# Products of zeros in TensorE's waits, and one shared product in another bank

### What is the reference?

```python
h = tok_ref(x, W_main, W_sx, W_sy, ...)            # (16, 196, 128), patch projections, layer norm
h = concatenate([h, txt], axis=1)                  # (16, 324, 128)
h = h + attn_ref(layernorm(h))                     # q, k, v; q*sigmoid(q); decay; 8 heads; relu
h = h + ffn_ref(layernorm(h))
# ffn_ref: top-1 of 8 experts; silu(x @ w1[e]) * (x @ w3[e]) @ w2[e]
#          + gelu(x @ sw1) @ sw2                   # the shared expert
```

### Which lines change?

A tile `idle` of 128x128 zeros is made by VectorE at the start. `turn_over` multiplies it by itself a given number of times into part of an accumulator bank that nobody reads at the time. It is called once before TensorE waits for the patch weights (26 products), before the token products of images 0, 1 and 2 (20, 24, 22) and before the rows of images 0, 1 and 15 are turned (20, 5, 8). In `turn_xin` the wait for `xin_done` moves behind the other waits and the fillers. The shared products `hidden(0, 1)` and `hidden(0, 2)` swap banks, with the waits that go with them: `hidden(0, 1)` now waits for the first gelu, `hidden(0, 2)` for the slot table.

```diff
+        idle = sb("idle", [P, P])
...
-            return shared_ps[q % 2] if c == 0 else quad[:, q, :]
+            return shared_ps[q // 2 if q < 3 else 0] if c == 0 else quad[:, q, :]
...
+        TURNS_AHEAD_OF_WEIGHTS = 26
+        TURNS_AHEAD_OF_TOKENS = {0: 20, 1: 24, 2: 22}
+        TURNS_AHEAD_OF_ROWS = {0: 20, 1: 5, 15: 8}
...
+            def turn_over(into, n):
+
+                for _ in range(n):
+                    nc.tensor.matmul(into, idle[:, :], idle[:, :], start=True, stop=True)
...
             def tokens(i):
...
+                if i in TURNS_AHEAD_OF_TOKENS:
+                    turn_over(quad[:, 1, 0:P], TURNS_AHEAD_OF_TOKENS[i])
                 pe.wait_ge(s["grid_done"], i + 1)
...
             def turn_xin(i):
 
-                pe.wait_ge(s["xin_done"], i + 1)
-
                 if i >= 4:
                     pe.wait_ge(s["nt_copied"], i - 3)
                 elif i > 0:
                     pe.wait_ge(s["xt_copied"], i)
                 if i == 3:
                     pe.wait_ge(s["mixed_s"], TILES)
+                if i in TURNS_AHEAD_OF_ROWS:
+                    turn_over(quad[:, 1, 0:P] if i < 2 else xt_ps[:, 0:P], TURNS_AHEAD_OF_ROWS[i])
+                pe.wait_ge(s["xin_done"], i + 1)
...
+            pe.wait_ge(s["idle_made"], 1)
+            turn_over(quad[:, 1, 0:P], TURNS_AHEAD_OF_WEIGHTS)
             pe.wait_ge(s["w_in"], 16)
             run_images(step, 0, STEPS)
...
-                elif c == 0 and q == 1:
+                elif c == 0 and q == 2:
                     pe.wait_ge(s["pos_done"], 1)
                 elif c == 0:
-                    pe.wait_ge(s["gelu_done"], q - 1)
+                    pe.wait_ge(s["gelu_done"], 1 if q == 1 else 2)
...
+            nc.vector.memset(idle[:, :], 0.0).then_inc(s["idle_made"], 1)
             nc.vector.memset(warm[:, :], 0.0).then_inc(s["warm_made"], 1)
```

More of the change, by code:

```diff
@@ L282, in build @@
         down_ps = [quad[:, 2, 0:P], quad[:, 3, 0:P]]
-        names = """const_in const_late txt_late warm_made par_in w_in qkvw_in txt_in expert_in shared_in
+        names = """const_in const_late txt_late warm_made idle_made par_in w_in qkvw_in txt_in expert_in shared_in
             pad_made pad_written rows_tail grid_init
```

### What does the profiler show before the change?

The page is one execution under the profiler, slowest core; times in us unless marked ns, Lnnn a source line. Parts: engine busy times, 40 slices in busy tenths (PEclk is TensorE's granted clock), DMA queues, the critical chain, the costliest instruction groups (busy, mean ns, idle before and its releaser), DMA issues. The chain is left out here.

```text
span 472.2 us, 13300 instructions
## 1 busy us (share of the span) xinstructions
PE 427.0 (90%) x4174; PEld 331.8 (70%) x4175; DVE 267.7 (57%) x905; ACT 229.9 (49%) x562; POOL 292.1 (62%) x346
## 2 busy tenths in 40 slices
PE   3578899999999999998899999999999999999990
PEld 2455556666666665654446766778999999999990
DVE  1237999999999699999855551101333333333330
ACT  2445667777777477775453433243323332233320
POOL 4347656667676566676433667731777777776771
PEclk9668999999999799999779999999999999999996
DMA  8941002323333032111102329433787888888830
GB/s 299 351 142 55 20 11 76 103 78 103 103 82 101 18 98 74 52 30 52 52 16 55 107 83 297 129 87 80 233 263 239 275 249 264 252 259 246 262 102 0
DMA packets 48502, 63.76 MB, mean 135 GB/s; under 512 B 6278, under 2 KB 37512, under 8 KB 48322
## 3 DMA queue, kind: packets, MB, share of 16 engines
q1 hardware_dynamic: 43778, 54.32, 38.0%
q0 software_dynamic: 4384, 8.06, 5.5%
q10 hardware_dynamic: 288, 0.70, 0.4%
HBM read 49.11 MB, written 12.27 MB: 130 GB/s over the span
## 5 line engine op out<-in xcount | busy, mean ns | idle before, releaser
L664 POOL DMA_INDIRECT out<-work,token_buf x48 | 48.9, 1019 | 22.3 <-issue 19.8
L655 POOL DMA_INDIRECT work<-base_rows,token_buf x48 | 49.0, 1022 | 17.0 <-issue 13.5
L1532 DVE TENSOR_TENSOR work<-quad,const_sb 98x784 f32<-98x784 f32 (+1 forms) x48 | 50.5, 1052 | 7.6 <-PE quad L1083 7.4
L994 PE MATMUL bank<-x_sb,patch_w_sb 128*128 128x196 f32 x180 | 49.2, 375 | 6.1 <-DMA patch_w_sb<-in_patch_w 6.1
L1430 PE MATMUL quad<-w_sb,x_sb 128*128 x384 | 50.8, 275 | 0.0
L1413 PE MATMUL bank<-row_t,w_sb 128*128 128x128 f32 x384 | 50.8, 275 | 0.0
L607 POOL DMA_INDIRECT sorted_rows<-packed,slot_of x41 | 40.0, 976 | 16.0 <-issue 12.4
L1430 PEld LDWEIGHTS quad<-w_sb,x_sb 128*128 128x128 f32 x384 | 46.7, 192 | 0.2 <-issue 0.2
L1413 PEld LDWEIGHTS bank<-row_t,w_sb 128*128 128x128 f32 x384 | 46.7, 192 | 0.0
L952 ACT ACTIVATE row_t<-bank 128x128 f32<-128x128 f32 x48 | 13.3, 278 | 68.0 <-PE bank L1400 68.0
L1037 PE MATMUL bank<-qkv_w_sb,xin_t 128*128 128x384 f32 x96 | 43.6, 539 | 2.6 <-ACT xin_t L780 1.4
(11 more groups left out here) (154 smaller groups left out, 938.1 us busy)
## 6 DMA issues: line engine op xcount, KB each, us to landing
w_sb<-in_w SPq DMA_DIRECT2D x48, 512.0 KB
x_sb<-in_x SPq DMA_DIRECT2D x15, 588.0 KB, 4.3
token_buf<-sorted_rows SPq DMA_DIRECT2D x48, 66.0 KB
rows<-base_rows SPq DMA_DIRECT2D x10, 256.0 KB, 4.4
base_rows<-rows SPq DMA_DIRECT2D x10, 256.0 KB, 3.6
w_sb<-in_w SPq DMA_DIRECT2D x1, 2048.0 KB, 9.2
base_rows<-rows SPq DMA_DIRECT2D x16, 98.0 KB
base_rows<-rows SPq DMA_DIRECT2D x16, 64.0 KB
```

What stands on the lines that cost most here:

```text
L655: nc.gpsimd.indirect_dma_start(out=base_c[:, off % 4, :], out_offset=None, in_=base_rows, in_offset=bass.IndirectOffsetOnAxis(ap=id_of(off ...
L664: nc.gpsimd.indirect_dma_start(out=out_rows, out_offset=bass.IndirectOffsetOnAxis(ap=id_of(off), axis=0), in_=fin_c[:, off % 4, :], in_off ...
L994: mm = nc.tensor.matmul(patch_ps(i), patch_w_sb[:, k, :], x_sb[:, i % 3, k, :], start=(k == 0), stop=(k == KC - 1))
L1532: nc.vector.tensor_tensor(probs[0:w, t % 2, :, 0:w].rearrange("p (r e) n -> p r e n", e=2), score_ps(t), const("causal")[0:w, 0:w].unsquee ...
```

### What were the times without the change?

| what | value |
|---|---|
| time, median of 3 executions | 479.81 us (472.6 to 480.39) |
| the profiled execution's own time | 474.09 us |
| its span | 472.2 us |
| TensorE products, busy | 427.0 us (90%) |
| VectorE / ScalarE / GpSimd, busy | 267.7 / 229.9 / 292.1 us |
| mean granted TensorE clock | 0.951 |

### What did the forecast say?

VectorE, busy 10.89 of 12 us, was taken to bound the steady part, so the start's delay stays. Sum: 474.09 + 3 (late start) - 1 (tail) = about 476 us; range 470 to 483 us.

### Faster or slower?

Run time went up by 2.3%.

The changed kernel takes 484.99 us (median of 4 executions, 484.7 to 487.63) against 476.63 us for the kernel before (4 executions): a ratio of 1.0234, 95% interval 1.0152 to 1.0315. It is slower; whether by more than 2% the interval leaves open. The profiled execution took 485.18 us with a span of 482.8 us, 10.6 us longer than the span before.

A forecast was written before the change was run, and what follows sets the result against it.

The forecast's parts named there:

- The rounds stay as they are, and the delay is carried unchanged through the steady part: Steady part: VectorE is busy 10.89 of 12 us, so the some 3 us delay of the first images is not won back.
- The first images about 3 us late: Start: fillers on TensorE's in-order queue outlast their waits; first images some 3 us late when the steady part begins.
- 0.6 us at the patch products: Start: 26 fillers end 2.4 us after the weights land; patch products need about 2.0 instead of 3.77 us, leaving +0.6.
- four overruns of some 2 us: Start: the following 20, 24, 20 and 22 fillers each last some 2 us longer than the wait they sit in.
- 2.5 and 1.5 to 2 us: Start: the low-clock stretch from 22.18 to 33.83 shortens by about 2.5 us, the one behind it by 1.5 to 2.
- what the faster clock gives back behind the second row turn: Start: the stretch behind 33.83, after the one from 22.18, shortens by 1.5 to 2 us.
- A gain of 1 us in the tail: Tail: the shared product in another bank skips its 1.87 us slot-table wait; the score product still waits for VectorE's mask; 1 us gained.
- The strongest way to the other side: Fillers hold full clock from the first microsecond, overrun little: some 5 us at start, 1.5 more in tail; about 467 us.

### Why was the prediction wrong?

The kernel became slower, 1.0234 of the time before (1.0152 to 1.0315), for two reasons. Fillers that outlast their waits make the first images 5.4 us late, and one moved wait, through a stall of one VectorE step beside GpSimd, lengthens the rounds of the pipeline (one image each) from 13.03 to 13.88 us, 6.2 us in all (net of the 3.2 us that the kernel before lost to a round at a low clock). The forecast was about 476 us with a range of 470 to 483; 484.99 us lies outside. From the 474.09 us that the forecast started at, the late start alone would have stayed inside (474.09 + 5.4 - 1 = about 478.5 us); the longer rounds took it out.

- **The rounds stay as they are, and the delay is carried unchanged through the steady part.** This step failed. The forecast took the rounds as they were, since VectorE bounds them, and asked only whether a late start is won back. It gave the wait that the diff moves behind the others no term at all. In the kernel before, the weights of the row turn are loaded at 100.81, 0.06 us after ScalarE has finished the rows (99.49 + 1.26 = 100.75); with the rows waited for last it is 0.12 us (107.40 + 1.26 = 108.66 to 108.78). Why the load starts later behind that order is not shown; that it does is: 0.05 us with the order put back, 0.12 us with the wait moved alone. The 0.06 us passes down TensorE's queue to the product that turns the mixed rows back, for which VectorE's residual addition waits, and a short VectorE step of the key norm behind it (`guess`, 24 columns) then starts 0.05 us after a GpSimd operation instead of 0.01 us. It takes 1.45 us instead of 0.18, in front of the rotation of the queries and keys. With the order of the two waits put back, the changed kernel had rounds of 13.03 us and took 479.16 us; with the wait moved alone, the kernel before had rounds of 13.88 us and took 481.83 us; with the step issued one place earlier on VectorE, and the wait and all the fillers left in place, the changed kernel had rounds of 13.02 us and took 479.89 us. So the stalled step is the way by which the wait lengthens the rounds. Issuing the step behind the rotation did not help (13.60 us a round, 485.87 us): there two steps stalled in turn, 0.79 and 0.56 us.
- **The first images about 3 us late.** The direction was right, the size was not: 5.4 us. The terms named (0.6 us at the patch products, four overruns of some 2 us, less 2.5 and 1.5 to 2 us) add up to 4.1 to 4.6 us and not to 3, so part of the miss is in the sum. That fillers would outlast their waits was seen, with good numbers (forecast 4.4, 5.3, 4.4 and 4.9 us, measured 4.63, 5.52, 4.68 and 5.07). The mis-sized term is what the faster clock gives back behind the second row turn: 1.5 to 2 us were forecast. That turn was 5.9 us late (35.39 to 41.32), the fourth image 5.4 us, so 0.5 us came back; TensorE finished its products sooner and then waited for ScalarE and VectorE. With the wait order put back and fewer fillers (12, 9, 9, 10 and 17 where the change has 26, 20, 24, 22 and 20) the fourth image came at 42.72 us instead of 51.97, and the kernel took 7.9 us less.
- **A gain of 1 us in the tail.** The profiles differ by 1.0 us there, but not by the mechanism named; that the number fits is luck. The shared product in the other bank no longer waits 1.87 us for the slot table; it waits 2.81 us for the gelu of the first shared product, which stands behind a table load on ScalarE. These are the timeline's lines after, of ScalarE and TensorE:

```profile
245.29 1.28 ACT L875 ACT_TABLE_LOAD   x1
246.58 0.60 ACT L875 ACTIVATE x_sb<-bank 128x512 f32<-128x512 f32 x1
...
247.23 1.77 PE L1244 MATMUL bank<-normed_t_all,sw_sb 128*128 128x512 f32 x2 [2.81 <-ACT x_sb L875]
```

It begins 28.5 us after the last token products (218.74), as before (207.11 to 235.55, 28.4 us): the swap did not bring it forward. What is shorter lies behind it: that product and the next shared one took 1.77 and 1.19 us, against 2.07 and 2.05 before, where the clock stayed low longer (the granted clock reads 0.53 from 239.0 to 241.5 us there, 0.84 from 250.5 to 252.0 us after). The kernel with the same swap and the wait order put back, where they took 2.07 and 2.08 us, has a tail of 265.3 us against 265.1 before, and the kernel before with the wait moved alone, which has no swap, one of 264.3 us. The swap was not run alone.
- **The strongest way to the other side** was that the whole low-clock start comes back, some 5 us. With the fewer fillers, 3.9 us of it did come back at the fourth image; with the counts of the change none did.

The page "SBUF — State Buffer" of the Trainium skill, section "Who interferes with whom", says that a VectorE instruction with two inputs in SBUF contends with a GpSimd instruction that reads SBUF, and that the order of issue decides which of the two blocks. The traces agree: 0.18 us when the step was issued early enough to be over before GpSimd began, 1.45 us when it came 0.05 us behind GpSimd. In the kernel before it began 0.01 us behind GpSimd's recorded start and took 0.18 us as well; which of the two was issued first there the trace cannot tell. The rotation, whose one input is an accumulator bank, ran beside GpSimd in 0.41 us.

### What carries over to other kernels?

Count a filler's length against the wait it sits in, and count that wait from where the fillers in front of it leave the engine; whatever outlasts its wait is delay. A moved wait is a change of its own: here 0.06 us decided which of two engines came first, and nearly every round paid 0.85 us for it. Compare the length of one round before and after, not only the shares of busy time, and then look for an operation whose duration changed though its shape did not.

### What was not expected of the hardware?

- A stall lasted over two operations of the other engine: 1.45 us is what is left of GpSimd's operation of 0.64 us and the whole of the 0.86 us one behind it. In the kernel with the step behind the rotation two steps waited for one each (0.79 and 0.56 us).
- The granted clock in a window stood at the upper level while products ran at the slower pace. In the kernel before, the row of the first 12 us reads 1.00, yet the patch products in it took 3.77 us, against 2.15 us after; the next image's twelve took 3.70 us in a stretch that reads 0.59. The length of a known product tells it.
- TensorE was busy 11.29 of 12 us, and then its granted clock fell to the lower level for 6.8 us in the steady part of the kernel before, and a round took 15.88 us. In the kernels with the wait order put back and with fewer fillers a round of 15.87 and 15.86 us came the same way; in the two kernels with rounds of 13.88 us it was not seen. What makes the clock fall there stays open. The windows of the kernel before: length, busy time and count of PE, PEld, DVE, ACT and POOL, then clock.

```profile
0.00:12.00 12.00, 3.77 (x12) 3.48 (x13) 1.66 (x9) 3.34 (x7) 5.71 (x10) 1.00 0.86 299
...
140.00:152.00 12.00, 11.29 (x139) 7.39 (x140) 11.23 (x44) 8.73 (x24) 8.34 (x12) 1.00 0.34 101
152.00:160.00 8.00, 8.00 (x69) 4.88 (x68) 5.43 (x21) 4.40 (x13) 3.54 (x6) 0.57 0.17 52
```
